# Sums of one dilation unit moved from GpSimd to TensorE, and half of a second layer placed earlier

### What does this kernel compute?

```python
# x: (8, 128, 16, 16). Layer 1: per dilation (1, 2, 4, 8), 32 channels, 2 heads each
x = x + _L0_conv_ref(_gn(x), w_qkv, w_gate, b_gate)
#   qkv = w_qkv @ x ; per dilation: 3x3 neighbours of k and v at that dilation (zero padded)
#   attn = softmax_over_9(sum_hd q * k_neighbour * scale)
#   out = sum_over_9(attn * v_neighbour) * gate[dilation]
x = x + _L1_conv_ref(_gn(x), W_qkv, b_qkv, W_proj, b_proj)
#   p = W_qkv @ x + b ; 4 heads of 32 channels, q = k = v = p
#   att = softmax(p p^T * scale) (32x32) ; out = W_proj @ (att p) + b
# _gn: group norm of 32 groups of 4 channels over all pixels, eps 1e-5
```

### Which lines change?

GpSimd no longer adds the products of unit (0,3). `restore` adds these nine products itself, in 32x32 tiles accumulating in PSUM (48 matmuls in place of 16), waits for the products of (0,3) rather than for GpSimd's sums of it, and stands after `spread(1,0,1)` rather than after `spread(1,1,0)`. VectorE's residuals of the first half are moved between its products of (1,0) and (1,1), its variances likewise. The first half's second layer is issued earlier: both projections of group 1, the transposes of group 0 and the attention of group 0 stand between the last spreads; transposes and attention of group 1 and the fuse of group 0 stand before `sum_second_part`, and the fuse and finish of group 1 before the projections of the second half. Some clock-keeping matmuls are added.

```diff
-POOL_SUMS = (ND, 2)
+POOL_SUMS = (ND - 1, 2)
-RSQRT_AFTER = ((1, 0, 6), (1, 1, 0))
+RSQRT_AFTER = ((1, 0, 5), (1, 0, 7))
...
# restore()
+                pe.wait_ge(pv_ready, 12)
+                s = LAST_UNIT
-                whole = [(s, 4) for s in range(ND)]
-                add_tiles(0, whole, whole, finished=True)
+                whole = [(s, 4) for s in range(POOL_SUMS[0])]
+                add_tiles(0, [(s, slot) for slot in (4, 3, 5, 1, 0, 2, 7, 6, 8)] + whole, [(s, 8)] + whole, finished=True)
...
# VectorE
-            for i in range(3):
+            for i in range(2):
                 multiply_pv(1, 0, i)
+            first_residual(0)
+            multiply_pv(1, 0, 2)
+            first_residual(1)
+            second_variance(0)
             multiply_pv(1, 1, 0)
-            first_residual(0)
-            first_residual(1)
+            second_variance(1)
...
-            for n in range(4):
+            for n in range(3):
                 add_column(n)
             attention_shift(0)
-            for n in range(4, len(COLUMN_STEPS)):
+            for n in range(3, len(COLUMN_STEPS)):
                 add_column(n)
             attention_divide(0)
+            attention_shift(1)
             first_residual(2)
             first_residual(3)
-            copy_fused(0, 0)
+            attention_divide(1)
             second_variance(2)
             second_variance(3)
+            copy_fused(1, 0)
...
# TensorE
-            for i in range(3):
+            for i in range(2):
                 spread(1, 0, i)
+            restore()
+            spread(1, 0, 2)
             spread(1, 1, 0)
-            restore()
+            group_stats(0)
+            keep_clock(1)
             spread(1, 1, 1)
+            keep_clock(1)
+            group_stats(1)
+            keep_clock(1, BANK[1] + 1)
             spread(1, 1, 2)
-            group_stats(0)
+            keep_clock(2, BANK[1] + 1)
             spread(1, 2, 0)
-            group_stats(1)
+            project_second(0, 0)
             spread(1, 2, 1)
-            keep_clock(1, BANK[1] + 1)
+            project_second(0, 1)
             spread(1, 2, 2)
-            project_second(0, 0)
+            transpose(0, 0)
+            project_second(1, 0)
             spread(1, 3, 0)
+            transpose(0, 1)
+            project_second(1, 1)
             spread(1, 3, 1)
-            project_second(0, 1)
+            attention(0)
             spread(1, 3, 2)
             for i in range(2):
-                transpose(0, i)
+                transpose(1, i)
             sum_first_part()
-            attention(0)
-            project_second(1, 0)
+            attention(1)
+            for i in range(2):
+                fuse(0, i)
             sum_second_part()
             for i in range(2):
-                fuse(0, i)
+                finish(0, i)
...
             group_stats(2)
+            for i in range(2):
+                fuse(1, i)
             group_stats(3)
+            for i in range(2):
+                finish(1, i)
...
-            for i in range(2):
-                fuse(1, i)
             for i in range(2):
                 transpose(3, i)
             attention(2)
-            for i in range(2):
-                finish(1, i)
             attention(3)
```

More of the change, by code:

```diff
@@ L37 @@
 PT_ON_ACT = ((0, 0), (0, 1), (1, 0), (1, 1), (3, 0), (3, 1))
-MT_ON_DVE = ((0, 0), (3, 1))
-MT_ON_ACT = ((0, 1), (1, 0), (1, 1), (2, 0), (2, 1), (3, 0))
-POOL_SUMS = (ND, 2)
+MT_ON_DVE = ((1, 0), (3, 1))
+MT_ON_ACT = ((0, 0), (0, 1), (1, 1), (2, 0), (2, 1), (3, 0))
+POOL_SUMS = (ND - 1, 2)
 COLUMN_UNIT = 2
 COLUMN_STEPS = ((4, 3), (1, 0), (7, 6), (4, 5), (1, 2), (7, 8))
-RSQRT_AFTER = ((1, 0, 6), (1, 1, 0))
+RSQRT_AFTER = ((1, 0, 5), (1, 0, 7))
 F32 = mybir.dt.float32
@@ L502, in _ @@
             norm(1, 1)
-            for i in range(2):
-                copy_pT(0, i)
-            attention_exp(0)
+            copy_pT(0, 0)
             copy_projection(1, 0)
-            squares(2)
-            copy_fused(0, 1)
+            copy_pT(0, 1)
             copy_projection(1, 1)
-            squares(3)
             for i in range(2):
                 copy_pT(1, i)
+            attention_exp(0)
+            for i in range(2):
+                copy_fused(0, i)
             attention_exp(1)
+            squares(2)
+            squares(3)
+            copy_fused(1, 1)
             for g in range(2, 4):
@@ L516, in _ @@
                     copy_projection(g, i)
-            for i in range(2):
-                copy_fused(1, i)
             for i in range(2):
@@ L636, in multiply_pv @@
                 dve.wait_ge(spread_ready, c + 1)
-                if ph and chunk == 0:
+                if ph and chunk == 0 and s < POOL_SUMS[0]:
                     dve.wait_ge(added, ADDS * (s + 1))
+                if ph and chunk == 0 and s == LAST_UNIT:
+                    dve.wait_ge(restored, SLOTS)
                 c0, c1, co = columns(DIL[s], ci)
@@ L759, in _ @@
             multiply_pv(0, 3, 2)
-            for i in range(3):
+            for i in range(2):
                 multiply_pv(1, 0, i)
+            first_residual(0)
+            multiply_pv(1, 0, 2)
+            first_residual(1)
+            second_variance(0)
             multiply_pv(1, 1, 0)
-            first_residual(0)
-            first_residual(1)
+            second_variance(1)
             for i in range(1, 3):
                 multiply_pv(1, 1, i)
[L767 to L770, removed]
+            for i in range(3):
                 multiply_pv(1, 2, i)
@@ L787, in _ @@
                 norm(2, i)
-            attention_shift(1)
             second_norm_bias(3)
@@ L791, in _ @@
                 norm(3, i)
-            attention_divide(1)
             second_residual(0, 0)
@@ L797, in _ @@
             attention_shift(2)
+            second_residual(1, 0)
             attention_divide(2)
             attention_shift(3)
-            second_residual(1, 0)
+            second_residual(1, 1)
             attention_divide(3)
-            second_residual(1, 1)
             for i in range(2):
@@ L1049, in _ @@
             keep_clock(6)
-            for i in range(3):
+            for i in range(2):
                 spread(1, 0, i)
+            restore()
+            spread(1, 0, 2)
             spread(1, 1, 0)
-            restore()
+            group_stats(0)
+            keep_clock(1)
             spread(1, 1, 1)
+            keep_clock(1)
+            group_stats(1)
+            keep_clock(1, BANK[1] + 1)
             spread(1, 1, 2)
-            group_stats(0)
+            keep_clock(2, BANK[1] + 1)
             spread(1, 2, 0)
-            group_stats(1)
+            project_second(0, 0)
             spread(1, 2, 1)
-            keep_clock(1, BANK[1] + 1)
+            project_second(0, 1)
             spread(1, 2, 2)
-            project_second(0, 0)
+            transpose(0, 0)
+            project_second(1, 0)
             spread(1, 3, 0)
+            transpose(0, 1)
+            project_second(1, 1)
             spread(1, 3, 1)
-            project_second(0, 1)
+            attention(0)
             spread(1, 3, 2)
             for i in range(2):
-                transpose(0, i)
+                transpose(1, i)
             sum_first_part()
-            attention(0)
-            project_second(1, 0)
+            attention(1)
+            for i in range(2):
+                fuse(0, i)
             sum_second_part()
             for i in range(2):
-                fuse(0, i)
-            project_second(1, 1)
-            transpose(1, 0)
+                finish(0, i)
             group_stats(2)
-            finish(0, 0)
-            transpose(1, 1)
+            for i in range(2):
+                fuse(1, i)
             group_stats(3)
-            finish(0, 1)
-            attention(1)
+            for i in range(2):
+                finish(1, i)
             for i in range(2):
```

### Where does the old version spend its time?

The page is one execution under the profiler, slowest core; times in us unless marked ns, Lnnn a source line. Parts: engine busy times, 40 slices in busy tenths (PEclk is TensorE's granted clock), DMA queues, the critical chain, the costliest instruction groups (busy, mean ns, idle before and its releaser), DMA issues.

```text
span 79.6 us, 2509 instructions
## 1 busy us (share of the span) xinstructions
PE 68.4 (86%) x1028; PEld 49.4 (62%) x1028; DVE 64.8 (81%) x179; ACT 28.7 (36%) x91; POOL 41.9 (53%) x86
## 2 busy tenths in 40 slices
PE   4999897899995699899969879599997978999850
PEld 4989653566642467677759656387784756675530
DVE  2163999999999989999999699996799558967960
ACT  1772955964384000000030000707823291782200
POOL 7106028902930037999999999979994025000000
PEclk9999999999999999999999999999999999999999
DMA  1980064100000000000000000000000000012153
GB/s 14 314 294 37 0 143 97 35 0 8 0 0 4 0 12 0 0 0 4 8 0 0 0 0 8 0 0 0 0 8 0 0 0 8 4 70 70 66 198 132
DMA packets 2796, 3.06 MB, mean 38 GB/s; under 512 B 352, under 2 KB 2400, under 8 KB 2784
## 3 DMA queue, kind: packets, MB, share of 16 engines
q1 hardware_dynamic: 2496, 2.63, 10.8%
q10 hardware_dynamic: 288, 0.26, 1.0%
HBM read 1.84 MB, written 1.05 MB: 36 GB/s over the span
## 4 chain that ended last, share of the span: by engine, by line
DVE 52%; PE 34%; issue 6%; ACT 4%; POOL 1%; DVEq 0%; POOLq 0%
PE ps L812 32%; DVE qk L606 19%; DVE pv L647 11%; DVE x L671 2%; ACT pT L441 2%; DVE prob L626 2%; PE ps L972 2%; DVE smax L613 2%; DVE ssum L623 2%; DVE sums L574 1%; DVE xn L711 1%; DVE srec L624 1%; DVE xn L578 1%; POOL rstd L343 1%; DVE x L703 1%
## 5 line engine op out<-in xcount | busy, mean ns | idle before, releaser
L812 PE MATMUL ps<-prob,sel 64*128 64x192 f32 (+6 forms) x192 | 17.7, 313 | 3.1 <-DVE pv L647 2.0
L812 PE MATMUL ps<-xn,wp 128*32 128x256 f32 (+1 forms) x208 | 17.5, 384 | 1.3 <-ACT q L422 0.7
L647 DVE TENSOR_TENSOR pv<-ps,v 128x128 f32<-128x128 f32 (+7 forms) x32 | 17.0, 569 | 1.9 <-PE ps L812 0.9
L812 PEld LDWEIGHTS ps<-prob,sel 64*128 64x128 f32 x192 | 13.7, 186 | 7.3 <-DVE pv L647 4.6
L383 POOL TENSOR_TENSOR pv<-pv 128x240 f32<-128x240 f32 (+3 forms) x24 | 14.3, 607 | 0.5 <-DVE pv L647 0.5
L383 POOL TENSOR_TENSOR acc<-acc,pv 128x256 f32<-128x256 f32 (+4 forms) x20 | 12.7, 637 | 0.4
L812 PEld LDWEIGHTS ps<-xn,wp 128*32 128x32 f32 (+1 forms) x208 | 8.8, 116 | 6.1 <-ACT q L422 1.2
L812 PE MATMUL ps<-idle 128*128 128x128 f32 x68 | 11.4, 322 | 1.1 <-DVE idle L537 1.1
L343 POOL TENSOR_TENSOR rstd<-gvar,mhalf 128x2 f32<-128x2 f32 (+1 forms) x6 | 5.0, 825 | 13.3 <-DVE gvar L553 13.3
L606 DVE TENSOR_TENSOR qk<-q,k 128x672 f32<-128x672 f32 (+7 forms) x21 | 11.4, 607 | 0.0
L812 PEld LDWEIGHTS ps<-idle 128*128 128x128 f32 x68 | 9.9, 226 | 2.0 <-DVE idle L537 1.0
(11 more groups left out here) (81 smaller groups left out, 86.6 us busy)
## 6 DMA issues: line engine op xcount, KB each, us to landing
out_dram<-x SPq DMA_DIRECT2D x8, 128.0 KB, 1.7
gx<-x_dram SPq DMA_DIRECT2D x2, 256.0 KB, 4.3
gx<-x_dram ACTq DMA_DIRECT2D x2, 128.0 KB, 3.2
sel<-selc_dram SPq DMA_DIRECT2D x4, 64.0 KB, 2.6
wp<-wpack_dram SPq DMA_DIRECT2D x1, 194.0 KB, 4.1
gx<-x_dram SPq DMA_DIRECT2D x1, 192.0 KB, 2.9
wp<-wpack_dram SPq DMA_DIRECT2D x1, 131.0 KB, 2.3
gx<-x_dram SPq DMA_DIRECT2D x1, 128.0 KB, 3.0
```

Source lines behind the costliest of these rows:

```text
L647: last = nc.vector.tensor_tensor(o, a, b, ALU.mult)
L812: return nc.tensor.matmul(o, w, m, start=start, stop=stop)
```

### How fast was the old version?

| what | value |
|---|---|
| median time of 2 runs | 82.63 us |
| profiled execution, its own time | 81.5 us |
| its span in the profile | 79.6 us |
| TensorE (PE) busy | 68.4 us (86%) |
| VectorE (DVE) busy | 64.8 us (81%) |
| GpSimd (POOL) busy | 41.9 us (53%) |
| ScalarE (ACT) busy | 28.7 us (36%) |
| chain that ended last | DVE 52%, PE 34%, issue 6%, ACT 4% |
| granted TensorE clock | full in nearly all of the span |

### What was predicted before the run?

The prediction took the kernel to be bound by turns by VectorE's products and TensorE's ordered spreads, restores and second layer. It summed 82.63 + 1.6 - 1.0 = 83.2 us and predicted 83.1 us, range 81.2 to 84.5 us.

### Faster or slower?

Run time went up by 3.1%.

The changed kernel takes 84.17 us (median of 11 runs, 83.98 to 85.51) against 82.63 us; the ratio is 1.0307, 95% interval 1.0285 to 1.033, so it is slower by some 2.5 us. In some executions of these kernels, the one before among them, the mean granted TensorE clock is lower (0.94 to 0.98 in place of 0.99 to 1.00) and the time some 1.2 to 4.9 us longer; the ratios, and the times given for the experiments, leave those out, which is why 1.0307 is more than 84.17 / 82.63. The profiled executions of the two kernels took 81.5 and 83.82 us, with spans of 79.6 and 82.0 us and full clock.

What follows compares the result with a forecast made beforehand.

Steps and rivals of the forecast that it cites:

- GpSimd's additions of (0,3) hold the restore back to 48.07 us: At the restore in the kernel before: GpSimd's eight additions of unit (0,3) were said to delay it to 48.07 us.
- The new restore takes 2.4 us and ends at 48.3 us; VectorE stands 1.1 us: After two second-half spreads: 96 instructions from 45.89 us, ending 0.5 us earlier than before; VectorE, out of products, waits.
- The second half's residual comes 1.6 us late: Up to that residual, before at 62.70 us: TensorE gains 1.7 and 2.3 us of work, against 2.4 us idle.
- On the slow side: Between the last spreads: each piece put there stalls VectorE in full, residual 2.7 us late, time 84.4 us.
- 1.0 us come back in the tail: After the second half's residual: group 1's fuse leaves the chain, 0.57 us; second statistics wait less, 0.4 us.
- GpSimd gains nothing that counts: On GpSimd: it loses the eight additions of unit (0,3); the forecast sum has no separate term for this.
- The two mis-sized terms: In the forecast sum: the second half's residual 1.6 us later, and 1.0 us back in the tail.

### Why was the prediction wrong?

The main cause of the 2.5 us: VectorE, whose products set the pace behind the first half, runs dry for 1.1 to 1.3 us waiting for the restore, which the change makes too long for the old place (behind four spreads of the second half) and asks for too early at the new one (behind two). In the kernel before, the restore was over at 48.78 us and VectorE came from its products to the residual at 49.20 us, with no wait (timeline of VectorE, kernel before):

```profile
47.33 1.87 DVE L647 TENSOR_TENSOR pv<-ps,v 128x720 f32<-128x720 f32 x2 [0.17 <-PE ps L812]
49.12 0.41 DVE L671 SCALAR_TENSOR_TENSOR x<-ps,gx 128x256 f32<-128x256 f32 x1
```

With TensorE adding unit (0,3) at the old place and nothing else changed, the kernel took 1.0156 of the time before, and the one new wait of VectorE, 1.3 us, is the loss:

```profile
50.52 0.42 DVE L673 SCALAR_TENSOR_TENSOR x<-ps,gx 128x256 f32<-128x256 f32 x1 [1.31 <-PE ps L814]
```

With the restore at the new place and GpSimd adding as before, TensorE stood idle for 1.71 us instead of adding, VectorE stood 1.30 us all the same, and the kernel took 1.0197. With both, and the second layer still in its old order, it took 1.0228; and with the eight added products simply left out of the changed kernel that wait was gone and 1.6 us came back (82.42 us, 1.0115).

The rest is in two parts. About 0.6 us lie between 1.0156 and 1.0228, new place, early statistics and added clock-keeping matmuls together; there the first of VectorE's three products of (1,2) waits 0.4 us and the last 0.2 us, where neither waited before. Their shares were not tried apart, and the two intervals overlap. In the changed kernel the first of these waits fell from 0.41 to 0.21 us when the clock-keeping matmuls were left out. Some 0.6 us, from 1.0228 to 1.0307, come from the second layer moved up: it queues on TensorE ahead of the second half's sums, and behind the last product or between the last spreads makes no difference (the residual started at 65.50 us in both orders, though the last product was done 1.8 us earlier in one).

Point by point:

- *GpSimd's additions of (0,3) hold the restore back to 48.07 us.* Not so: in the kernel before these additions end at about 47.6 us, and the restore follows its spreads on TensorE without idle time, so its place in the order held it. Where the early restore had to wait for GpSimd, it started at 47.59 us.
- *The new restore takes 2.4 us and ends at 48.3 us; VectorE stands 1.1 us.* Right: 2.43 us, 48.37 us and 1.11 us. It was worked out from the rate of the same 32x32 tiles in the first sum of the second half.
- *The second half's residual comes 1.6 us late: 1.7 us of restore and 2.3 us of second layer are added to TensorE, and 2.4 us of its idle time take up the rest.* This is the step that failed: it came 2.7 us late (65.50 - 62.70, less 0.1 us by which that trace starts its spreads later). It was a sum of volume on one engine, and the stand of 1.1 us that I had just found was not carried through to it. VectorE has the same work to do in all, so the stand passes on in full unless VectorE had waits later that shrink. They don't shrink: with TensorE adding at the old place the later waits are the same 0.6 and 0.6 us as before, and the residual came 1.4 us late. So 1.1 to 1.3 us stand first, and the second layer's volume comes on top of it. Idle time on TensorE here is mostly time in which it waits for VectorE, and work put into it does not come free when VectorE itself is late: with those 1.7 us added at the old place, 1.6 of the 2.0 us for which TensorE was idle before, from the second half's first spread to its residual, were still there. (So it was 2.0 us, not 2.4; and the second layer's pieces added 1.5 us to TensorE's busy time there, 21.0 against 19.5 us without them, not 2.3.)
- *The added clock-keeping matmuls*, some 1.4 us of TensorE, were not in the sum at all. They cost nearly nothing: without them TensorE stood idle in their place and 0.2 us came back up to the residual. To put them into the sum would have brought it to 3.0 us, near the 2.7 us measured, by luck.
- *On the slow side, pieces of the second layer between the last spreads stall VectorE, the residual is 2.7 us late and the time 84.4 us.* The numbers came, the mechanism did not: with these pieces put behind the last spread, VectorE's last product came 1.8 us earlier and the residual no earlier.
- *1.0 us come back in the tail.* Too much by 0.6 us. From the second half's residual to the last one it takes 78.93 - 65.50 = 13.4 us, against 76.52 - 62.70 = 13.8 us. The finish of group 1, moved ahead of the second half's projections, waits 0.84 us for a copy on VectorE that stands behind the second statistics (the change also gives this copy, of group 1, to VectorE; ScalarE made it before), and so the projections begin only at 70.37 us, behind it; the norm that they read was done by about 69.85 us. This is read from the trace alone and was not tried. With the second layer in its old order behind the early restore the tail is the old 13.8 us, so the 0.4 us do belong to the second layer's new order.
- *GpSimd gains nothing that counts.* That was implied and right: the 2.5 us of additions taken from it turn into a wait of 1.74 us for the first product of (1,0) and one of 0.90 us, and its last addition ends at 60.27 us (60.76 us before), while the sum that needs it starts only at about 64 us.

The two mis-sized terms add up: 2.7 - 0.4 = 2.3 us measured in the spans, where 1.6 - 1.0 = 0.6 us was forecast. The side on which it would end was right, its size not. That 84.17 us lies inside the range of 81.2 to 84.5 us is luck: the sum began at the median of 82.63 us, 1.1 us above the 81.5 us of the profiled execution from which its rows come.

### What carries over to other kernels?

Moving work onto the engine that feeds the pace-setter costs time if the pace-setter then runs dry, even when the receiving engine's idle total looks large enough; here 1.7 us of matmuls cost 1.3 us beside 2.0 us of idle time. So find the first moment at which the pace-setter has nothing ready, and pass that wait on to the end unless later waits of the same engine shrink. A consumer placed earlier needs its producer to be earlier by as much; here the residual was asked for 1.9 us sooner (47.27 against 49.20 us) and was ready only 0.4 us sooner (48.37 against 48.78 us). Work whose result is not on the path to the end is better left behind the sums that are; here that was worth some 0.6 us.

### What did the runs show of the hardware?

VectorE's additions from SBUF to SBUF took up to 775 ns for 128x144 elements in the kernel before while GpSimd was adding, and 300 to 302 ns in the changed kernel, where GpSimd had finished. From the view of that line, in the kernel before and in the changed kernel (ns: shortest, median, longest):

```profile
L664 DVE TENSOR_TENSOR pv<-pv x4: 298/537/775, 58.0 to 60.9; 128x144 f32<-128x144 f32 x4
L664 DVE TENSOR_TENSOR acc<-acc,pv x2: 357/594/830, 57.7 to 59.4; 128x192 f32<-128x192 f32 x2
```

```profile
L666 DVE TENSOR_TENSOR pv<-pv x4: 300/302/302, 61.7 to 63.0; 128x144 f32<-128x144 f32 x4
L666 DVE TENSOR_TENSOR acc<-acc,pv x2: 347/348/348, 61.4 to 62.5; 128x192 f32<-128x192 f32 x2
```

In the kernel before, the three that started from 58.0 to 59.4 us were slow, each beside an addition of some 0.7 us on GpSimd; the one at 57.72 us took 357 ns although GpSimd was adding, and the two from 60.71 us, where GpSimd was at its end, were quick. The products, which read one operand from PSUM, show nothing of the kind: the first two chunks of (1,0) took 1.77 us in both kernels, beside GpSimd's additions in the one and for some 1.0 us beside its wait in the other. The Trainium skill, page "SBUF — State Buffer", section "Who interferes with whom", describes a port pair of VectorE and GpSimd that one instruction holds alone, for VectorE operations with two SBUF inputs against GpSimd operations that read SBUF; these durations agree with it.

The granted TensorE clock can fall late in these kernels. In the profiled execution without the added clock matmuls (85.13 us), the busy time by stretch (engines in the order PE, PEld, DVE, ACT, POOL, then the granted clock, DMA share and GB/s):

```profile
64.00:68.00 4.00, 3.45 (x64) 2.25 (x44) 2.49 (x15) 2.40 (x12) 0.27 (x1) 1.00 0.00 0
68.00:70.00 2.00, 1.16 (x5) 0.93 (x5) 1.63 (x9) 0.21 (x1) 1.13 (x2) 0.88 0.01 4
70.00:72.00 2.00, 2.00 (x6) 1.61 (x5) 1.07 (x3) 0.45 (x1) 0.00 (x0) 0.50 0.01 4
72.00:74.00 2.00, 2.00 (x11) 1.56 (x10) 0.42 (x1) 1.14 (x4) 0.00 (x0) 0.77 0.22 70
```

TensorE waited 0.31, 0.23 and 0.84 us between 66 and 69.1 us, and then ran at 0.50, the lower of its two levels (1.2 of 2.4 GHz), for some 3 us. Six instructions of the second half's projections took 2.69 us, against 1.46 us in the changed kernel's profile, which has the same waits (0.32, 0.24 and 0.84 us) at full clock. The trace with the spreads of (1,3) put ahead, which has all the clock-keeping matmuls, falls to 0.50 at the same place with waits of 0.32, 0.24 and 0.84 us. So what decides is not to be seen in these traces. The Trainium skill, page "TensorE: Matmul & The Clock Gate", Part 1, has these two levels and has them follow the engine's recent activity; the levels agree with the 0.50 here.
